# Fused attention as straight code with five outputs ahead, low parts on GpSimd, and output biases behind expert 0's first chunk

## The edit

The fused stage is written out without loops for all 16 chunks. Five outputs of chunk 0 are made ahead instead of eight, in the order v0, k0, v1, v2, v3, k1, k2, k3; the other three, and those of all later chunks, follow one per double. Where a double has no output, the first product with the values goes between the two scores. The low parts of the context chunks 1 to 15 are made by GpSimd, and ScalarE's high parts of chunk 1 are spread over the first three doubles. In the experts' stage the bias products come behind hidden chunk 0 of expert 0, in other banks, and VectorE adds them to x there; the first output chunk waits for them.

```diff
-    OUTPUTS = [("v", 0), ("k", 0), ("v", 1), ("k", 1), ("v", 2), ("k", 2), ("v", 3), ("k", 3)]
-    first_banks = [proj[:, :], o[:, :]] + [s[r][:, h * NQ:(h + 1) * NQ] for r in range(SR) for h in range(2)]
+    OUTPUTS = [("v", 0), ("k", 0), ("v", 1), ("v", 2), ("v", 3), ("k", 1), ("k", 2), ("k", 3)]
+    AHEAD = 5
+    first_banks = [proj[:, :], o[:, :]] + [s[r][:, h * NQ:(h + 1) * NQ] for r in range(2) for h in range(2)]
+
+    def output_of(n, j):
+        m, k = n + (j + AHEAD) // DOUBLES, (j + AHEAD) % DOUBLES
+        return (m, *OUTPUTS[k]) if m < NCH else None
+
+    def splits_of(n, j):
+        if j < ET - 1:
+            return [(1, d) for d in ((0, 1), (2,), (3,))[j]] if n == 0 else []
+        return [(n + 2, j - ET + 1)] if j < 2 * ET - 1 and n + 2 < NCH else []
...
+        @block.gpsimd
+        def _(pool):
+            for m in range(1, NCH):
+                b = m % 2
+                for d in range(ET):
+                    pool.wait_ge(c_hi_ready, ET * m + d + 1)
+                    nc.gpsimd.tensor_tensor(c_lo[b][:, d, :], c[:, d, :], c_hi[b][:, d, :].bitcast(F32),
+                                            ALU.subtract).then_inc(c_lo_ready, 1)
...
-                if isinstance(n, int) and n == 0 and step < 2:
-                    pe.wait_ge(k_lo_ready, NG - 1 + step)
-                    pe.wait_ge(v_ready, KT - 1 + step)
+                if n == 0 and step == 0:
+                    pe.wait_ge(v_ready, KT)
...
-            def pair(i, last):
-                for b in range(2):
-                    n = 2 * i + b
-                    begins, ends = isinstance(n, int) and n == 0, last and b == 1
-                    for j in range(DOUBLES):
-                        scores(i, b, 2 * j)
-                        if j == 0 and not begins:
-                            project(n, b, *OUTPUTS[-1], proj[:, :], False)
-                        elif j > 0 and not ends:
-                            project(n + 1, 1 - b, *OUTPUTS[j - 1], proj[:, :], False)
-                        scores(i, b, 2 * j + 1)
-                        for step in (2 * j - 2, 2 * j - 1):
-                            if step >= 0:
-                                outputs(n, b, step)
-                            elif not begins:
-                                outputs(n - 1, 1 - b, step + STEPS)
-
-            for (kind, i), bank in zip(OUTPUTS, first_banks):
-                project(0, 0, kind, i, bank, True)
-            rolled(pe, PAIRS, pair)
+            for (kind, i), bank in zip(OUTPUTS[:AHEAD], first_banks):
+                project(0, kind, i, bank, True)
+            for n in range(NCH):
+                for j in range(DOUBLES):
+                    scores(n, 2 * j)
+                    if output_of(n, j):
+                        project(*output_of(n, j), proj[:, :], False)
+                    else:
+                        outputs_behind(n, 2 * j - 2)
+                    scores(n, 2 * j + 1)
+                    if output_of(n, j):
+                        outputs_behind(n, 2 * j - 2)
+                    outputs_behind(n, 2 * j - 1)
...
+                for j in range(DOUBLES):
+                    exps(n, 2 * j)
+                    if output_of(n, j):
+                        keep(*output_of(n, j), proj[:, :])
+                    for m, d in splits_of(n, j):
+                        split(m, d)
+                    exps(n, 2 * j + 1)
...
-    bias_banks = [yp[:, :], tp[:, :]] + [hp[1][:, 2 * t:2 * t + 2, :].rearrange("p a n -> p (a n)") for t in range(2)]
+    bias_banks = [yp[:, :], tp[:, :]] + [turn[:, 2 * t:2 * t + 2, :].rearrange("p a n -> p (a n)") for t in range(2)]
...
             def output_biases():
+                pe.wait_ge(xg_hi_ready, 1)
...
-                if isinstance(n, int) and n == 1:
-                    pe.wait_ge(x_stands, QT)
...
+                if mc == 0 and isinstance(e, int) and e == 0:
+                    pe.wait_ge(x_stands, QT)
...
             def expert(e, last):
                 hidden(e, 0)
-                if not (isinstance(e, int) and e == 0):
+                if isinstance(e, int) and e == 0:
+                    output_biases()
+                    pe.wait_ge(joins_made, 1)
+                else:
                     join_parts(e - 1)
                 hidden(e, 1)
                 output(e, 0)
...
             gather()
-            output_biases()
-            pe.wait_ge(joins_made, 1)
             rolled(pe, NX, expert)
...
-                    if mc == 0 and not (isinstance(e, int) and e == 0):
+                    if mc == 0 and isinstance(e, int) and e == 0:
+                        dve.wait_ge(biased, 1)
+                        for t in range(QT):
+                            nc.vector.tensor_tensor(x_sb[:, t, :], x_sb[:, t, :], bias_banks[t], ALU.add).then_inc(x_stands, 1)
+                    elif mc == 0:
                         keep_tail(e - 1)
...
             split_in(0, 0)
-            place_rows()
             dve.wait_ge(lo_gathered, 1)
             nc.vector.tensor_copy(xg_lo[:, :, :], hp[0][:, :, 0:CAP]).then_inc(xg_lo_ready, 1)
-            dve.wait_ge(biased, 1)
-            for t in range(QT):
-                nc.vector.tensor_tensor(x_sb[:, t, :], x_sb[:, t, :], bias_banks[t], ALU.add).then_inc(x_stands, 1)
+            place_rows()
```

More of the change, by code:

```diff
@@ L267, in attend_stream @@
     DOUBLES = STEPS // 2
-    PAIRS = NCH // 2
     w_hi, w_lo, bk, c, c_loaded = a.w_hi, a.w_lo, a.bk, a.c[0], a.c_loaded[0]
@@ L284, in attend_stream, with slot @@
     o_done = p_used[PR - 1]
-    s_uses = [len(range(r, 4 * STEPS, SR)) for r in range(SR)]
-    s_last = [max(range(r, 4 * STEPS, SR)) for r in range(SR)]
-    OUTPUTS = [("v", 0), ("k", 0), ("v", 1), ("k", 1), ("v", 2), ("k", 2), ("v", 3), ("k", 3)]
-    first_banks = [proj[:, :], o[:, :]] + [s[r][:, h * NQ:(h + 1) * NQ] for r in range(SR) for h in range(2)]
+    OUTPUTS = [("v", 0), ("k", 0), ("v", 1), ("v", 2), ("v", 3), ("k", 1), ("k", 2), ("k", 3)]
[8 more added lines that the diff above has]
+        return [(n + 2, j - ET + 1)] if j < 2 * ET - 1 and n + 2 < NCH else []
+    def slot(n, step, pair):
+        use = 2 * (STEPS * n + step) + pair
+        return use % SR, use // SR
     def exped(n, step, pair):
@@ L308, in _, with project @@
             sp.wait_ge(a.late_loaded, 16 * len(late))
+        @block.gpsimd
[6 more added lines that the diff above has]
+                                            ALU.subtract).then_inc(c_lo_ready, 1)
         @block.tensor
         def _(pe):
-            def project(m, b, kind, i, bank, early):
+            def project(m, kind, i, bank, early):
+                b = m % 2
                 if kind == "v":
@@ L316, in project @@
                     if not early:
-                        pe.wait_ge(k_lo_ready, NG * m + i)
+                        if i < 2:
+                            pe.wait_ge(k_lo_ready, NG * m + i)
+                        else:
+                            pe.wait_ge(v_ready, KT * m + i)
                     if i == 0:
@@ L322, in project @@
                     if not early:
-                        pe.wait_ge(v_ready, KT * m + i + 1)
+                        if i == 0:
+                            pe.wait_ge(v_ready, KT * m + 1)
+                        elif i == 1:
+                            pe.wait_ge(v_ready, KT * (m + 1))
+                        else:
+                            pe.wait_ge(k_lo_ready, NG * m + i)
                 for part, (lhs, rhs) in enumerate(products):
@@ L332, in project, with scores @@
                 last.then_inc(v_done if kind == "v" else k_done, 1)
-            def scores(i, b, step):
-                n, g, t = 2 * i + b, step // KT, step % KT
+            def scores(n, step):
+                g, t = step // KT, step % KT
                 if t == 0:
                     pe.wait_ge(k_lo_ready, NG * n + g + 1)
-                if isinstance(n, int) and n == 0 and step < 2:
-                    pe.wait_ge(k_lo_ready, NG - 1 + step)
-                    pe.wait_ge(v_ready, KT - 1 + step)
+                if n == 0 and step == 0:
+                    pe.wait_ge(v_ready, KT)
                 for pair in range(2):
[L343 to L349, removed]
+                    before = 2 * (STEPS * n + step) + pair - SR
+                    if before >= 0:
+                        m, rest = before // (2 * STEPS), before % (2 * STEPS)
+                        pe.wait_ge(p_ready[rest // 2 % PR], exped(m, rest // 2, rest % 2))
                 for part, (keys, queries) in enumerate(((k_hi, q_hi), (k_lo, q_hi), (k_hi, q_lo))):
                     for j in range(HG):
-                        rows, r = slice(j * D, (j + 1) * D), ((b * STEPS + step) * 2 + j // 2) % SR
+                        rows, r = slice(j * D, (j + 1) * D), slot(n, step, j // 2)[0]
                         last = nc.tensor.matmul(s[r][:, j % 2 * NQ:(j % 2 + 1) * NQ], keys[rows, g, t * P:(t + 1) * P],
@@ L356, in scores, with outputs @@
```

(78 more changed lines are left out.)

## The program it belongs to

```python
x = x + _L0_xattn_ref(_layernorm(x), ctx, ctx, ctx, ctx, ...)   # 16 heads of 32; q from x, k and v from ctx
x = x + _L0_attn_ref(_layernorm(x), ...)
x = x + _L0_ffn_ref(_layernorm(x), ...)

# _L0_xattn_ref
q = query @ wq.T + bq
k = k_full @ wk.T + bk
v = v_full @ wv.T + bv
attn = softmax(q k^T * scale)                                   # per head
out = (attn @ v) @ out_proj_weight.T + out_proj_bias

# _L0_ffn_ref
top_w, top_idx = top_k(x @ W_gate, 2); top_w = softmax(top_w)
for e in range(8):
    h = gelu(x @ W_in[e] + b_in[e], approximate=False)
    out = out + combine[..., e, None] * (h @ W_out[e] + b_out[e])
```

## The kernel as it stood

| | |
|---|---|
| median of 3 runs | 1398.62 us (1395.69 to 1401.46) |
| the profiled execution | 1399.07 us, span 1397.3 us |
| TensorE busy | 1291.0 us (92%) |
| VectorE busy | 982.6 us (70%) |
| ScalarE busy | 807.3 us (58%) |
| GpSimd busy | 49.2 us (4%) |
| TensorE in 176 to 274 us (fused stage) | 96.98 of 98.00 us, granted clock 1.00 |
| TensorE in 274 to 290 us | 12.30 of 16.00 us, granted clock 0.89 |
| TensorE in 386 to 960 us | 539.11 of 574.00 us, granted clock 0.98 |
| TensorE in 1038 to 1052 us (gather, output biases) | 11.29 of 14.00 us, granted clock 0.50 |
| TensorE in 1052 to 1080 us (expert 0 begins) | 27.86 of 28.00 us, granted clock 0.56 |

### Profiler output for the unedited kernel

How to read it: one execution, slowest core, us unless ns; L and a number is a source line. 1 busy time by engine, 2 the same in 40 slices (tenths; PEclk the granted TensorE clock), 3 DMA queues, 4 the chain that set the end, 5 groups by cost and what they waited for, 6 DMA issues and landing times. The chain is left out here.

```text
span 1397.3 us, 22964 instructions
## 1 busy us (share of the span) xinstructions
PE 1291.0 (92%) x9274; PEld 806.2 (58%) x9274; DVE 982.6 (70%) x847; ACT 807.3 (58%) x950; POOL 49.2 (4%) x56
## 2 busy tenths in 40 slices
PE   5899999899989989989989999976879999999994
PEld 4655555455545545545545555423668787888783
DVE  5377888777868868868877787887535666676662
ACT  3477676676757757757667676663023544455551
POOL 0000000000000000000000000001010100011110
PEclk9899999999999999999999999998855999999998
DMA  4110100000100000010000100202613776667641
GB/s 161 50 31 1 31 19 13 32 1 31 31 2 31 10 23 31 1 32 18 14 32 1 31 1 1 96 12 97 223 67 114 231 258 220 214 216 253 208 128 41
DMA packets 52827, 105.09 MB, mean 75 GB/s; under 512 B 4232, under 2 KB 4360, under 8 KB 52720
## 3 DMA queue, kind: packets, MB, share of 16 engines
q1 hardware_dynamic: 49392, 96.26, 20.2%
q0 software_dynamic: 3344, 7.47, 2.2%
HBM read 95.25 MB, written 9.52 MB: 75 GB/s over the span
## 5 line engine op out<-in xcount | busy, mean ns | idle before, releaser
L469 DVE TENSOR_TENSOR p_sum<-p_sum,as_p 128x2048 f32<-128x2048 f32 x252 | 577.2, 2290 | 182.3 <-ACT as_p L422 181.6
L422 ACT ACTIVATE as_p<-as_s 128x1024 f32<-128x1024 f32 x512 | 496.4, 1023 | 149.4 <-PE as_s L353 149.3
L368 PE MATMUL as_o<-as_p,as_v 128*32 128x512 f32 x2048 | 246.0, 598 | 0.5 <-DVE o_acc L477 0.5
L353 PE MATMUL as_s<-as_q_hi,as_k_hi 32*128 32x512 f32 x1024 | 131.5, 502 | 40.3 <-issue 25.5
L353 PEld LDWEIGHTS as_s<-as_q_hi,as_k_hi 32*128 32x128 f32 x1024 | 50.0, 184 | 194.4 <-issue 193.3
L368 PEld LDWEIGHTS as_o<-as_p,as_v 128*32 128x32 f32 x2048 | 53.5, 109 | 124.8 <-issue 121.8
L353 PE MATMUL as_s<-as_q_lo,as_k_hi 32*128 32x512 f32 x1024 | 105.6, 397 | 0.0
L353 PE MATMUL as_s<-as_q_hi,as_k_lo 32*128 32x512 f32 x1024 | 105.2, 396 | 0.0
L1094 ACT ACTIVATE se_h<-se_hp,se_b_cur 128x160 f32<-128x160 f32 x128 | 43.3, 390 | 106.0 <-PE se_hp L1029 106.0
L1081 ACT ACTIVATE se_wi_hi<-ei_wi 128x2048 fp32r<-128x2048 f32 x32 | 61.1, 1909 | 65.7 <-DVE se_b_cur L1140 65.4
L1029 PEld LDWEIGHTS se_hp<-se_xg_hi,se_wi_hi 128*128 128x128 f32 x512 | 70.8, 200 | 29.6 <-issue 19.3
(11 more groups left out here) (240 smaller groups left out, 1642.7 us busy)
## 6 DMA issues: line engine op xcount, KB each, us to landing
ei_wi<-w_in SPq DMA_DIRECT2D x32, 1024.0 KB, 7.5
ei_wo<-w_out SPq DMA_DIRECT2D x32, 1024.0 KB, 5.6
as_c<-ctx_t SPq DMA_DIRECT2D x16, 1024.0 KB, 5.5
slots_scratch<-sa_blank POOLq DMA_DIRECT2D x1, 2605.0 KB, 18.7
pq_w<-xw_in SPq DMA_DIRECT2D x1, 2048.0 KB, 12.0
se_tokens<-slots_scratch SPq DMA_DIRECT2D x7, 256.0 KB, 5.4
x_sb<-x SPq DMA_DIRECT2D x4, 256.0 KB, 3.7
pq_wq<-xw_in SPq DMA_DIRECT2D x1, 1024.0 KB, 6.3
```

The lines of the kernel that those rows point to most:

```text
L353: last = nc.tensor.matmul(s[r][:, j % 2 * NQ:(j % 2 + 1) * NQ], keys[rows, g, t * P:(t + 1) * P], queries[rows, g, :], start=(part == 0), ...
L368: last = nc.tensor.matmul(o[j * D:(j + 1) * D, :], v[b][:, t, feats], p[step % PR][:, j * NQ:(j + 1) * NQ], start=(t == 0), stop=(t == KT ...
L422: nc.scalar.activation(p[step % PR][:, pair * 2 * NQ:(pair + 1) * 2 * NQ], s[u % SR][:, :], ACT.Exp, scale=SCALE).then_inc(p_ready[step % ...
L469: nc.vector.tensor_tensor(sums, sums, p[step % PR][:, :], ALU.add).then_inc(p_summed[step % PR], 1)
```

## Measured

Faster: a run takes 2.8% less time than it did.

| | before | after |
|---|---|---|
| median | 1398.53 us | 1360.03 us (1356.21 to 1362.81) |
| ratio | | 0.9723 (95% interval 0.969 to 0.9755) |
| profiled execution | 1399.07 us, span 1397.3 | 1358.81 us, span 1355.4 |
| VectorE busy | 982.6 us | 945.6 us |
| GpSimd busy | 49.2 us | 130.4 us |

Of the four executions of two of the kernels under "Experiments", one each took far longer, for a reason that isn't known (2461.69 us with TensorE's part alone written out, 4205.33 us with the low parts on VectorE): it is in their medians and left out of their ratios.

The account below looks back on a forecast made before the run. TensorE was taken to bound the fused attention stage, about 910 of 1397 us. Gains of 34.5 (loop), 4.5 (prologue, net) and 4 us (experts' head) sum to 43: 1398.6 - 43 = 1355.6 us, predicted as 1355, range 1343 to 1371.

Parts of the forecast that it names:

- TensorE's loop turns: Fused stage's loop: six TensorE waits for issue, 25.5 us, plus 1.5 us of slower clock each, 34.5 us gained.
- The prologue and the last chunk: Three outputs leave the prologue, 8.5 us; 4 us come back in chunk 0 and the last chunk; net 4.5 us.
- half-hidden products: Fused stage: products only partly hidden, counted with moved outputs, a new wait and chunk 2's load in 4 us lost.
- the 4 us that come back: Loss against the prologue's 8.5 us: outputs moved into chunk 0 and the last chunk, value-tile wait, chunk 2's load, products.
- The experts' head: Bias products leave expert 0's head: the 2.85 us wait for VectorE goes, clock may rise earlier; 4 us gained.
- GpSimd's part: Low parts moved to GpSimd take 0.68 us each from VectorE, which doesn't bound; worth nothing.
- The feared slowing of VectorE by GpSimd's reads: Fused stage: GpSimd's reads stretch VectorE's 2.29 us sums beyond TensorE's step; part of 64 us lost, slower at 0.03.
- The forecast rival: Fourteen more straight-code chunks starve engines of instructions; with GpSimd's reads 0.5 us per 128 double steps, 64 us; slower 0.03.

## Afterwards

### Why the prediction was right in the total, and where two terms missed

The prediction was 1355 us (1343 to 1371), faster with a chance of 0.94. The kernel took 1360.03 us against 1398.53, 38.5 us less where 43 were forecast. Of the 41.9 us between the two profiled executions, 4.0 lie in code that wasn't changed and that varies by as much from trace to trace, so the measured terms below come to less than 41.9.

**The main cause: TensorE's loop turns.** The prediction said that six stops of TensorE, 25.5 us of waiting for issue in the wait list, and 1.5 us of slow clock behind each were the price of the loop, 34.5 us. The mechanism and the size hold, the count doesn't. There were five stops of 4.66 to 5.36 us, 25.2 in all (277.69, 390.83, 505.45, 619.25 and 731.79 us); the sixth entry was one of 0.29 us at the loop's exit. The scores and projection behind the five took 1.38 to 2.82 us more than the usual 3.91, 9.06 us in all, where the prediction had 6 x 1.5 = 9: the count was one too high and the 1.5 us a little low (1.8 us on average), which met by luck. Chunks 2 to 14 took 726.76 us before and 691.28 after, 35.5 less. With nothing but the loops written out the kernel took 1363.69 us, and with TensorE's loop alone written out, ScalarE and VectorE still looping, 1366.22 us; both take 33 us from those thirteen chunks (693.63 and 693.91 us). VectorE and ScalarE turn their loops without a cost that can be seen. Whether that is because their bodies are short (VectorE's about 28 and ScalarE's about 44 instructions a chunk, TensorE's 416 matmuls) or for another reason, no run tells.

Each stop holds one transfer of 0.02 MB on the instruction queue, and three lie close around each turn, where straight code has one in about 16 us. In the straight code of the same thirteen chunks there are 44 such packets, and TensorE has no stop beyond 0.3 us. So a packet by itself costs nothing there. That the stop is a fetch that can't run ahead of the turn fits the packets, but it is not shown: no run changed the size of a fetch or of the loop's body. The Trainium skill's page "Advanced Engine Details and Errata" (Control Flow Timing) gives a compare-and-branch as about 108 ns. The stops here are 4.7 to 5.4 us, 43 to 50 times as long, so by that figure the branch isn't what is paid. The same page (ISA Cache) describes a small instruction cache of few lines, each of 16 KB or 256 instructions, to which a refetch at a loop's turn would fit; the packets agree with it in size (1.23 MB in 75 packets, 16.4 KB each), and no run here measures the cache.

**The prologue and the last chunk: net size and its two parts.** The prediction took 8.5 us off the prologue for three outputs and gave 4 back for an output moved into chunk 0, two moved into the last chunk, a new wait, the load of chunk 2 and "half-hidden products", 4.5 net. Measured net is 12.5 - 10.9 = 1.6 us. From the first projection to the start of chunk 1 the kernel gained 12.5 us, more than the three outputs of 2.8 us each: 9.1 us up to the first scores (24.11 to 15.01 us) and 3.4 behind them (57.17 to 53.73), where the output that went into chunk 0 fills the time in which TensorE stood 4.38 and 1.20 us for the first exponentials and then ran slowly. This is read from the traces; no run changed the prologue alone. The new wait for the last value tile cost 0.78 us, the load of chunk 2 one wait of 0.29 us.

The step that failed is the 4 us that come back: in the last chunk alone 10.9 us did. 3.04 of them are the two outputs that moved there, as thought, since a double (two steps of scores) with an output takes 6.64 us there and one without 5.10. With the two waits of the prologue that makes 4.1 us, the 4 of the prediction. The other 7.85 us had no place in the sum. Where a double has no output, the change puts the first product with the values between the two scores. At three places that product needs a bank which VectorE empties only behind its sums of 2.29 us each: TensorE stands for 2.27, 2.93 and 2.92 us, the second scores stand behind it, ScalarE gets nothing for up to 4.17 us, and the granted clock of the chunk is 0.91 instead of 1.00. The diff showed this reordering, and the prediction put no wait to it. With the old order put back in those five doubles the kernel took 1351.67 us (ratio to before 0.9684, 0.9656 to 0.9712), its last chunk 49.31 us instead of 57.16. The prediction also had it that no projection stood in the last chunk before; one did, and now there are three. The prologue gave more than was said and the order took more, and that the two partly cancel is luck.

**The experts' head: right sign, less than half the size.** The prediction took 4 us for the bias products behind the first hidden chunk: 2.85 us of waiting and some from an earlier rise of the clock. From the gather to expert 0's first output product it went from 37.65 to 36.00 us, 1.65 less. No run changed this part alone, but every trace agrees: 37.65 or 37.66 us in the three kernels with the old place of the bias products, 36.00 in the three with the new one. A wait of 1.01 us for VectorE's low parts took the place of the 2.85. The clock gave nothing: in both kernels it rose from 1.2 to 2.4 GHz inside the first output chunk (its first matmul of 0.39 or 0.40 us starts 3.84 and 4.29 us behind its first of all), so about the same work was done at the slow level.

**GpSimd's part: worth nothing, as said.** With the low parts back on VectorE the kernel took 1360.95 us and the thirteen chunks the same 691.28 us. TensorE is busy all through them, and VectorE has room: it waits for probabilities for 139.9 us between 156 and 790 us. The feared slowing of VectorE by GpSimd's reads didn't come: the sums of probabilities took 2291 ns on average with GpSimd at work and without, and none of them was due while a subtraction was under way. The Trainium skill's page "SBUF — State Buffer" (two separate sides) says that a GpSimd instruction that reads SBUF and a VectorE instruction with two SBUF inputs exclude each other for a whole instruction. The rows of this case fit that on GpSimd's side: its subtractions ran from 1280 to 1587 ns, longer when they started well before the end of a sum (1.28 us at 0.14 us before it, 1.46 at 0.31, 1.59 at 0.45). What it would cost VectorE isn't tested here, as no sum was ready to start during a subtraction.

The forecast rival, straight code that starves the engines of instructions, didn't come either: TensorE is busy for 691.28 of 691.28 us in the written-out chunks. It was ten chunks more of code and not the fourteen of the prediction: the code before held six, the first pair, the last and the loop's body.

### What to carry to other kernels

Look in the wait list for a few long waits of a fully busy engine for issue, and lay them beside its loop's turns and the packets of the instruction queue. If they match, write out that engine's code alone. Here the loops of ScalarE and VectorE could stay. When a filler is moved ahead of a product that feeds another engine, ask first what the filler waits for: an in-order queue passes that wait on to everything behind it, here 2.27 to 2.93 us three times. And an engine's relief is worth nothing where the bound engine shows no wait for it.

### What the runs showed that was not expected

One turn of TensorE's loop cost about 6.6 us (33.1 us in five), of which 4.7 to 5.4 us are the stop and the rest slower matmuls behind it. ScalarE and VectorE turned loops over as many chunks unseen. A GpSimd subtraction of 128x512 took 1.34 us on average where VectorE took 0.68, and the kernel was no slower for it. Its subtractions took longest, up to 1.59 us, where they started while one of VectorE's sums was still under way.
